# Statistics of x taken one tile further ahead, between x1's coefficient and the mask

### What does this kernel compute?

```python
edge_index = jnp.stack([src, dst])
x = x + _L0_gnn_ref(_layernorm(x, axis=-1), edge_index, L0_gnn_W, L0_gnn_b)
x = x + _L0_ffn_ref(_layernorm(x, axis=-1)[None], L0_ffn_ln_g, L0_ffn_ln_b, L0_ffn_w1, L0_ffn_w2)[0]
```

```python
def _quant_act_int8(x):
    amax = jnp.maximum(jnp.quantile(jnp.abs(x), 1.0 - BOUNDARY_RANGE), EPS)
    s = QMAX / amax
    q = jnp.clip(jnp.round(x * s), QMIN, QMAX) / s
    return x + jax.lax.stop_gradient(q - x)
```

### Which lines change?

At the end of x1's coefficient in step k the vector engine now takes the statistics of x of tile k+3, ahead of the mask of tile k-3. Before, it took them at the head of step k+1, behind that mask. Only the first step still takes the statistics of tile k+2 at its head.

```diff
                 def step(k):
                     t, b, f, e = k.plus(1), k.plus(-1), k.plus(2), k.plus(3)
                     edges = e.odd == 0 and e.within(0, TILES)
-                    if f.within(0, TILES):
+                    if isinstance(k.i, int) and k.t == -1:
                         x_stats(dve, st, f)
                     if edges:
                         g_stats(dve, st, e)
...
                         v.tensor_scalar(cf["e"][:, s, 1:2], mv["e"][:, s, 0:1], cf["e"][:, s, 0:1], -1.0, ALU.mult, ALU.mult)\
                             .then_inc(S["x1_coef_ready"], 1)
+                    if f.plus(1).within(0, TILES):
+                        x_stats(dve, st, f.plus(1))
                     t = k.plus(-3)
                     if t.within(0, TILES):
                         dve.wait_ge(S["abs_ready"], t.t + 1)
```

### What does the profiler show before the change?

The page is one execution under the profiler, slowest core; times in us unless marked ns, Lnnn a source line. Parts: engine busy times, 40 slices in busy tenths (PEclk is TensorE's granted clock), DMA queues, the critical chain, the costliest instruction groups (busy, mean ns, idle before and its releaser), DMA issues. The chain is left out here.

```text
span 1406.3 us, 24143 instructions
## 1 busy us (share of the span) xinstructions
PE 1132.1 (81%) x6934; PEld 601.1 (43%) x6934; DVE 1220.2 (87%) x2644; ACT 736.0 (52%) x973; POOL 628.2 (45%) x393
## 2 busy tenths in 40 slices
PE   3599998999999999999999999999912888222322
PEld 3455554544444444444444454444411666110000
DVE  8778899898989899999999898989867999777887
ACT  7455555566566666565656666666621999100000
POOL 1245654656566565656565656656523223000000
PEclk8799999999999999999999999999955999655555
DMA  4345535545465555555554545454339998439999
GB/s 153 121 136 174 184 122 162 180 159 185 158 185 164 182 176 179 179 172 186 163 180 159 184 163 181 164 187 156 137 135 408 388 373 316 180 114 391 418 418 393
DMA packets 90377, 294.12 MB, mean 209 GB/s; under 512 B 13628, under 2 KB 13636, under 8 KB 90340
## 3 DMA queue, kind: packets, MB, share of 16 engines
q1 hardware_dynamic: 72036, 231.72, 47.7%
q10 hardware_dynamic: 11264, 40.97, 7.2%
q0 software_dynamic: 7040, 21.00, 5.1%
HBM read 149.74 MB, written 122.92 MB: 194 GB/s over the span
## 5 line engine op out<-in xcount | busy, mean ns | idle before, releaser
L909 PE MATMUL prod<-Whi,yhi 128*128 128x512 f16 x1264 | 377.3, 380 | 6.6 <-PEq L394 2.8
L909 PE MATMUL prod<-Wlo,yhi 128*128 128x512 f16 x1264 | 376.5, 380 | 0.0
L909 PE MATMUL prod<-Whi,ylo 128*128 128x512 f16 x1264 | 376.4, 379 | 0.0
L831 POOL TENSOR_TENSOR rows_b<-rows_b,lng 128x1024 f32<-128x1024 f32 x79 | 188.8, 2390 | 94.6 <-ACT rows_b L857 93.7
L303 POOL TENSOR_TENSOR rows_b<-rows_a,rows_b 128x1024 f16<-128x1024 f32 x40 | 85.3, 2132 | 255.8 <-ACT rows_b L291 249.1
L833 POOL TENSOR_TENSOR rows_b<-rows_b,lnb 128x1024 f32<-128x1024 f32 x79 | 188.7, 2388 | 6.2
L909 PEld LDWEIGHTS prod<-Wlo,yhi 128*128 128x128 f16 x1264 | 123.9, 98 | 150.1 <-issue 1.6
L909 PEld LDWEIGHTS prod<-Whi,ylo 128*128 128x128 f16 x1264 | 123.8, 98 | 149.6 <-issue 0.8
L909 PEld LDWEIGHTS prod<-Whi,yhi 128*128 128x128 f16 x1264 | 119.6, 98 | 144.6 <-issue 14.0
L951 DVE SCALAR_TENSOR_TENSOR mask<-rows_b,brk 128x1024 f32<-128x1024 f32 (+1 forms) x75 | 149.5, 1993 | 1.9 <-ACT rows_b L866 1.9
L281 ACT ACTIVATE rows_a<-rows_a,cf_x 128x1024 f32<-128x1024 f32 x79 | 97.9, 1240 | 89.3 <-DVE cf_x L242 89.3
(11 more groups left out here) (304 smaller groups left out, 1755.1 us busy)
## 6 DMA issues: line engine op xcount, KB each, us to landing
rows_a<-in_x SPq DMA_DIRECT2D x78, 512.0 KB, 4.5
x_rows<-x SPq DMA_DIRECT2D x78, 512.0 KB, 2.9
h_rows<-rows_b SPq DMA_DIRECT2D x78, 512.0 KB, 4.5
x_resident<-h_rows SPq DMA_DIRECT2D x78, 512.0 KB, 5.3
rows_a<-rows_b SPq DMA_DIRECT2D x160, 128.0 KB, 2.4
x_resident<-x_rows SPq DMA_DIRECT2D x40, 512.0 KB, 14.9
out_rows<-x_resident ACTq DMA_DIRECT2D x40, 512.0 KB, 5.7
o_x<-x_rows SPq DMA_DIRECT2D x38, 512.0 KB, 6.7
```

The source lines that it names most:

```text
L831: nc.gpsimd.tensor_tensor(hs[:, b.slot, :], hs[:, b.slot, :], lng[:, :], ALU.mult).then_inc(S["h1_ready"], 1)
L909: last = nc.tensor.matmul(prod[t.odd][:, hh], y[:, t.odd, dd], W[:, d, hh], start=(d == 0 and y is yhi and W is Whi), stop=(d == DC - 1 an ...
```

### What were the times without the change?

| what | us |
|---|---|
| time, median of three runs (lowest to highest) | 1406.43 (1406.11 to 1406.82) |
| the profiled execution's own time | 1408.08 |
| its span | 1406.3 |
| busy: PE, DVE, ACT, POOL | 1132.1, 1220.2, 736.0, 628.2 |
| 200 to 1000 us, PE waited for z (ScalarE, L281) | 9.3, 16 times |
| the same, DVE waited for ScalarE's root of x1's variance (L982) | 12.9, 33 times |
| the same, DVE waited for its own MAX8 (L954) | 11.0, 64 times |
| median from issue to landing of a load of x (L227) | 4.5 |

### What did the forecast say?

The prediction took the vector engine to pace the main stage, with TensorE close behind. Stalls of 0.9 and 0.3 plus 1.2 lost minus 1.5 gained made +0.9 us per pair, 33 us over some 37 pairs: 1439 us, range 1402 to 1466.

### What happened to the run time?

Slower: a run takes 3.4% more time than it did.

| what | before | after |
|---|---|---|
| time, median (lowest to highest), us | 1406.44 (1406.11 to 1406.82) | 1454.22 (1452.74 to 1456.28) |
| ratio to before, 95% interval | 1 | 1.0338 [1.0325, 1.0351] |
| span of the profiled execution, us | 1406.3 | 1452.1 |
| vector engine busy, us | 1220.2 | 1200.7 |
| vector engine's wait for loads of x, whole kernel, us | 2.2 in 2 waits | 62.6 in 72 waits |

The account below looks back on a forecast made before the run.

Parts of the forecast that it names:

- That the vector engine sets the pace: Main stage, 24.28 us per two tiles: the vector engine paces, though TensorE is busy 23.86; its losses lengthen the stage.
- The wait for the load: Statistics of x in their new place stall for their load: 0.9 us in the other step, about 0.3 in the edge step.
- The mask's meetings with GpSimd: Edge step's mask clears GpSimd's subtraction, gaining about 1.5 us; the other mask falls into its multiplication, losing about 1.2.
- That a gain of the vector engine would be worth 0.4 to 0.6 us per pair: Main stage: a vector engine gain is worth at most the 0.4 to 0.6 us that TensorE has idle.
- the way to a faster kernel that the prediction named: Second mask slips into a GpSimd gap, shorter stall, 0.5 us less per pair: about 1388 us; faster by over 0.2%: 0.22.
- That an earlier root on ScalarE buys nothing: The statistics' earlier root on ScalarE gains nothing, since nobody waits for it.

### Why was the prediction right in direction, and where its size was off?

The main cause of the 47.8 us is the vector engine's wait for the load of x: 62.6 us in all in the changed kernel, against 2.2 in the kernel before. With the statistics in their new place but taken of a tile that had landed, so that nothing was left to wait for, the kernel took 1410.43 us against 1408.5 before (ratio 1.0016, where the change itself has 1.0338). So the new order without the wait costs about 2 us, and the wait the rest, about 95% of it ((0.0338 - 0.0016) / 0.0338).

**That the vector engine sets the pace: held.** In the kernel before, with nothing moved but the load of x, put back behind another store, a wait of 40.7 us stood on the vector engine and the time rose by 34.5. There was little slack to hide it in: the load can only go out when x1, the sum that the vector engine writes in the same step, is there, so it cannot run ahead while the vector engine does other things.

**The wait for the load: right mechanism, mis-sized.** This is the term of the sum that was off. It was put at 0.9 us in the step without gathered neighbours and 0.3 in the step with them, 1.2 us per pair of tiles. Between 200 and 1000 us it measured 52.7 us in 31 pairs, 1.7 each. The 0.3 was right (0.3 in the mean). The 0.9 measured about 1.4 in the mean, from 0.5 to 2.6. That figure rested on one load of the kernel before that landed 3.9 us after its issue; in the changed kernel that kind of load took 3.7 to 5.3 us between 250 and 1000 us. The spread goes with GpSimd's gather of neighbours: issued under 3 us behind the gather, the load took 4.8 to 5.3 us, over 4 us behind it 3.7 to 4.4. Before, every such load stood 4.4 to 5.1 us behind the gather and took 3.7 to 4.4, so the sampled figure was sound for the old order and not for the new one. The change brought the load closer: from the start of GpSimd's subtraction, which the gather follows, to the load's issue it was 9.07 us in the step read before and 7.42 and 7.35 in two steps after, and 1.5 us of that is the gain of the mask, which stands between. The prediction added this gain and the wait as if they did not touch. With the statistics put behind the mask instead, the old distance and landings of 3.8 to 4.3 us came back. No run moved the gather alone, so its part in the slow landing is read off the traces.

**The mask's meetings with GpSimd: right, and a little better than forecast.** The mask is the instruction ahead of the search for each row's largest values. The forecast was 1.5 us gained in one step and 1.2 lost in the other. The mask beside GpSimd's subtraction fell from 2.75 to 1.23 us, the other rose from 1.28 to 2.45 in one step and to 2.82 in the next pair, and over the kernel its 75 masks fell from 149.5 to 128.3 us, 0.6 us per pair (21.2 over some 37 pairs) instead of 0.3. This error and that of the wait, 0.5 per pair too small, partly cancelled. The Trainium skill, "SBUF — State Buffer", section "SBUF: two separate sides", says that a VectorE instruction with two SBUF inputs and a GpSimd instruction that reads SBUF share a port pair as an exclusive lock: whichever starts first keeps it for the whole instruction, and the other blocks. The trace agrees: with the order of the change and no load to wait for, a mask that started 0.07 us behind a GpSimd multiplication of 2.36 us took 3.38, and GpSimd's next instruction, started while that mask was still running, took 3.21 us instead of 2.36.

**That a gain of the vector engine would be worth 0.4 to 0.6 us per pair: not reached.** With the wait taken away, the mask's gain of 16.7 us between 200 and 1000 us was there, but the comparisons that build the hit matrix had moved into GpSimd's instructions in turn and took 13.9 us more (35.1 against 21.2). So the way to a faster kernel that the prediction named, about 1388 us by a shorter stall and a free mask, was closed twice: the stall was longer, and without it another instruction took the mask's place in the collision.

**That an earlier root on ScalarE buys nothing: in accord.** With the statistics taken early, of a landed tile, the root came early too, and the time stayed at that of before. A gap that the prediction did not have is small: in the changed kernel, between 200 and 1000 us, gaps of the vector engine at x1 and behind the reciprocal of x's coefficient, in which it waited for no load and no other engine, came to 15.0 us (10.3 + 4.7), where before those and the one ahead of the statistics came to 11.7 (5.5 + 3.7 + 2.5).

### What carries over to other kernels?

Before an instruction on an in-order engine is moved ahead, look for when its input lands, not only for when it is needed: one whose load is released by the same step has a fixed distance from that release, and moving it under that distance turns a free transfer into a stall for everything behind it. Take the landing time from many issues and by kind of step, as only the late ones cost, and ask what the change does to the transfers beside it: a time gained elsewhere in the step can bring the load nearer to another transfer. And where two engines slow each other, as the vector engine and GpSimd here, a swap can hand the collision to another instruction: sum all that could meet, not the one that is moved.

### What was not expected of the hardware?

The same 512 KB load took 3.7 to 4.4 us or 4.8 to 5.3 in one kernel, by how far behind GpSimd's gather of neighbours it was issued (over 4 us, under 3 us). Issuing it ahead of the store on the same queue did not help in that step: in the changed kernel with the load first it went out 2.5 to 3.1 us behind the gather and took 5.4 to 6.3 us, and in one such step the load took 5.9 and the store 6.6. In the kernel before, where the gather was 4.0 us or more ahead, the swap traded 0.4 us of the load's median landing (4.5 to 4.1) for 2.0 of the store's (2.9 to 4.9). Near the landing of the load that took 5.9 us the DMA engines were 0.93 busy:

```profile
514.80:516.80 2.00, 2.00 (x19) 1.36 (x18) 0.00 (x0) 1.89 (x3) 1.86 (x2) 1.00 0.93 373
```

That is the window of the changed kernel with the load ahead of the store: the vector engine (third busy time, 0.00) stands still for 2 us while 373 GB/s move. The Trainium skill, "DMA: Bandwidth & Descriptors", section "Issuing engines are not separate DMA queues", says that transfers of all issuing engines run on the same 16 DMA engines and interleave. This trace agrees so far as the load landed later the closer it followed the gather; which of the transfers in flight took the load's share was not isolated.
